# Vision tower with routed experts on one core: work moved around the step from the last token group to the first expert

### What does this kernel compute?

```python
h = tokenize(x)                                   # patches times weights, plus bias
h = h + attention(layernorm(h))                   # 8 heads, over the 32 images at each position
x = layernorm(h)
probs = softmax(x @ switch_w.T + switch_b)
routes, route_probs = argmax(probs), max(probs)
pos = rank of the token among those of its expert
keep = pos < capacity                             # capacity = 1.2 * N / E = 1382
y = buf[e, pos] @ expert_w[e].T + expert_b[e]     # for the kept tokens
out = h + where(keep, y, x) * route_probs
```

### Which lines change?

Five things move. `expert_scales` runs in the last group's step, and its transpose and matmul go to another PSUM buffer and between the query and key products. The last group's unrouted rows are scaled at the start of the placing instead of the end of the tower, and stored from there. The fill of the gather buffers no longer waits for the last store of unrouted rows. ScalarE writes the high parts of the first two experts' weights in one instruction from the raw ones. The low parts are made by VectorE at the start of `experts`, ahead of its first row tile, instead of by GpSimd in `place`.

```diff
@@ tower, TensorE
+            def expert_peaks(part):
+
+                if part == 0:
+                    pe.wait_ge(s["expert_peaked"], 1)
+                    pe.transpose(ac_ps[0:EXPERTS, 0, 0:P], expert_peak[:], ident[:]).then_inc(s["expert_peaks_mm"], 1)
+                else:
+                    pe.wait_ge(s["expert_peaked"], 3)
+                    pe.matmul(ac_ps[:, 1, 0:EXPERTS], sb["ones"][0:EXPERTS, :], peak_diag[:], start=True, stop=True).then_inc(s["expert_peaks_mm"], 1)
...
                 for e in range(DC + 1):
                     query_key(i, e)
+                    if last and e in (1, 2):
+                        expert_peaks(e - 1)
...
                 values(i, (0,))
+                if last:
+                    pe.wait_ge(s["expert_peaked"], 4)
                 content_scores(i, 0)
...
             step(GROUPS - 1, False, True)
-            expert_peaks()
@@ tower, VectorE
                 piece_peak(i)
+                if last:
+                    expert_scales()
...
             take_logits(GROUPS - 1)
-            expert_scales()
             gate_logits(GROUPS - 1)
@@ tower, GpSimd
-                for t in range(TPG):
+                for t in range(TPG if rows_too else 0):
                     pool.tensor_scalar(resid[:, t, :], resid[:, t, :], kept[:, 1, t:t + 1], kept[:, 2, t:t + 1],
                                        ALU.mult, ALU.add).then_inc(s["outd_ready"], 1)
...
-            unrouted(GROUPS - 1)
+            unrouted(GROUPS - 1, False)
@@ tower, SyncE
             store_normed(GROUPS - 1)
-            store_unrouted(GROUPS - 1)
@@ place, SyncE
             sp.wait_ge(sb["h2_stored"], 16 * GROUPS)
+            sp.dma_start(sb["gathered_rows"][:], io["rows"][0:ROW_SLOTS * P, :].rearrange("(p r) n -> p r n", p=P)).then_inc(rows_set, 16)
+            sp.wait_ge(last_rows, TPG)
+            sp.dma_start(io["out"][TOKENS - GTOK:TOKENS, :].rearrange("(t p) n -> p t n", p=P), resid[:]).then_inc(sb["outd_stored"], 16)
+            sp.wait_ge(rows_set, 16)
             sp.wait_ge(sb["outd_stored"], 16 * GROUPS)
-            sp.dma_start(sb["gathered_rows"][:], io["rows"][0:ROW_SLOTS * P, :].rearrange("(p r) n -> p r n", p=P)).then_inc(rows_set, 16)
-            sp.wait_ge(rows_set, 16)
@@ place, ScalarE
                 for c in range(DC):
-                    act.activation(w_up[:, half, c, :], w_raw[:, half, c, :], ACT.Copy, scale=sb["w_scale"][:, 0, half:half + 1]
-                                   ).then_inc(raw_scaled, 1)
-                for c in range(DC):
-                    act.wait_ge(raw_scaled, DC * half + c + 1)
-                    act.activation(w_hi[:, half, c, :], w_up[:, half, c, :], ACT.Copy).then_inc(sb["w_his"], 1)
+                    act.activation(w_hi[:, half, c, :], w_raw[:, half, c, :], ACT.Copy, scale=sb["w_scale"][:, 0, half:half + 1]
+                                   ).then_inc(sb["w_his"], 1)
@@ place, GpSimd
-            for half in range(2):
-                for c in range(DC):
-                    pool.wait_ge(sb["w_his"], DC * half + c + 1)
-                    pool.tensor_sub(w_lo[:, half, c, :], w_up[:, half, c, :], w_hi[:, half, c, :]).then_inc(sb["w_los"], 1)
+            pool.wait_ge(sb["h2_stored"], 16 * GROUPS)
+            for t in range(TPG):
+                pool.tensor_scalar(resid[:, t, :], resid[:, t, :], kept[:, 1, t:t + 1], kept[:, 2, t:t + 1],
+                                   ALU.mult, ALU.add).then_inc(last_rows, 1)
@@ experts, VectorE
+            for half in range(2):
+                for c in range(DC):
+                    split(0, half, c)
             rows_lo(0, 0)
             step(0, True, False)
```

More of the change, by code:

```diff
@@ L368, in tower @@
         gate_scale = buf("gate_scale", [P, 2, TPG])
-        kept = buf("kept", [P, 3, TPG])
+        kept = sb["kept"]
         halves = buf("halves", [P, 2, TPG, 2 * EXPERTS])
@@ L705, in expert_scales @@
                 dve.wait_ge(s["expert_peaks_mm"], 1)
-                link(dve.reduce_max(top_peak[:], turn_ps[0:EXPERTS, 0, 0:P], AX.X))
+                link(dve.reduce_max(top_peak[:], ac_ps[0:EXPERTS, 0, 0:P], AX.X))
                 link(dve.tensor_scalar(peak_diag[:], ident[0:EXPERTS, 0:EXPERTS], top_peak[:], None, ALU.mult))
                 dve.wait_ge(s["expert_peaks_mm"], 2)
-                link(dve.tensor_copy(expert_peak[:], turn_ps[:, 1, 0:EXPERTS]))
+                link(dve.tensor_copy(expert_peak[:], ac_ps[:, 1, 0:EXPERTS]))
                 link(dve.tensor_scalar(exponent[:, 0, :], expert_peak[:].bitcast(I32), 23, None, ALU.arith_shift_right))
@@ L951, in residual, with unrouted @@
                                        ALU.mult, ALU.add).then_inc(s["resid_ready"], 1)
-            def unrouted(g):
+            def unrouted(g, rows_too):
                 hold_until(pool, [(s["gate_p"], g + 1), (s["h2_stored"], 16 * g + 16)], pool_passed)
@@ L971, in step @@
                     coefficients2(i - 1)
-                    unrouted(i - 1)
+                    unrouted(i - 1, True)
                 centre(i)
@@ L1087, in place @@
         code = buf("code", [P, 2, SLOT_TILES])
-        w_up = buf("w_up", [P, 2, DC, D])
         base_ps = ctx.enter_context(nc.psum_tensor("base_ps", [P, D], F32))
         table_ps = ctx.enter_context(nc.psum_tensor("table_ps", [P, (SETS + 1) // 2, D], F32))
-        chain, total_ready, base_mm, table_mm, rows_set, lanes_hot, lanes_coded, slots_hot, raw_scaled = (
-            sem(n) for n in "chain total_ready base_mm table_mm rows_set lanes_hot lanes_coded slots_hot raw_scaled".split())
+        chain, total_ready, base_mm, table_mm, rows_set, lanes_hot, lanes_coded, slots_hot, last_rows = (
+            sem(n) for n in "chain total_ready base_mm table_mm rows_set lanes_hot lanes_coded slots_hot last_rows".split())
         def in_turns(x):
             return x.rearrange("p (s g i) -> p i g s", s=SIDES, g=SETS)
-        w_raw, w_hi, w_lo = sb["w_raw"], sb["w_hi"], sb["w_lo"]
+        w_raw, w_hi, resid, kept = sb["w_raw"], sb["w_hi"], sb["resid"], sb["kept"]
         block = ctx.enter_context(nc.Block())
@@ L1415, in build @@
         hold(whole, "chosen", [P, TILES, EXPERTS])
+        hold(whole, "kept", [P, 3, TPG])
         hold(whole, "counting", [P, EXPERTS, 1 + TPG])
```

### Where does the old version spend its time?

The page is one execution under the profiler, slowest core; times in us unless marked ns, Lnnn a source line. Parts: engine busy times, 40 slices in busy tenths (PEclk is TensorE's granted clock), DMA queues, the critical chain, the costliest instruction groups (busy, mean ns, idle before and its releaser), DMA issues. The chain is left out here.

```text
span 3232.5 us, 75912 instructions
## 1 busy us (share of the span) xinstructions
PE 3117.9 (96%) x29424; PEld 1954.9 (60%) x29424; DVE 1994.5 (62%) x3469; ACT 1229.7 (38%) x1915; POOL 1048.3 (32%) x1874
## 2 busy tenths in 40 slices
PE   4999999999999999999999999999999948999998
PEld 4666666666666666666666666666666634555554
DVE  4465656556565656565656565565656576777776
ACT  2434343434444443434343434344444442222221
POOL 1122222222222222232222222222222225777776
PEclk9999999999999999999999999999999979999999
DMA  4122131313131322222231313131313136257222
GB/s 165 64 83 106 68 116 68 106 68 106 68 106 68 106 74 100 82 91 93 81 107 67 116 68 106 68 106 68 106 69 105 61 124 207 61 158 255 69 63 68
DMA packets 148762, 312.55 MB, mean 97 GB/s; under 512 B 37772, under 2 KB 38412, under 8 KB 146160
## 3 DMA queue, kind: packets, MB, share of 16 engines
q1 hardware_dynamic: 109296, 259.40, 22.8%
q0 software_dynamic: 39424, 52.57, 5.1%
HBM read 219.17 MB, written 178.96 MB: 123 GB/s over the span
## 5 line engine op out<-in xcount | busy, mean ns | idle before, releaser
L422 PE MATMUL turn_ps<-wT_hi,qkv_hi_sb 128*128 128x384 f16 x1536 | 502.8, 327 | 3.6 <-DVE wT_lo L736 1.2
L423 PE MATMUL turn_ps<-wT_lo,qkv_hi_sb 128*128 128x384 f16 x1536 | 502.3, 327 | 0.0
L424 PE MATMUL turn_ps<-wT_hi,qkv_lo_sb 128*128 128x384 f16 x1536 | 501.7, 327 | 0.0
L422 PE MATMUL wide_ps<-tok_hi_sb,x_hi 128*128 128x512 f32 x864 | 357.0, 413 | 10.3 <-DVE x_lo L717 10.3
L717 DVE TENSOR_TENSOR x_lo<-x_raw_sb,x_hi 128x768 fp32r<-128x768 f32 x144 | 139.8, 972 | 345.8 <-ACT x_hi L599 345.8
L424 PE MATMUL wide_ps<-tok_hi_sb,x_lo 128*128 128x512 f32 x864 | 342.4, 396 | 0.0
L423 PE MATMUL wide_ps<-tok_lo_sb,x_hi 128*128 128x512 f32 x864 | 342.3, 396 | 0.0
L620 ACT ACTIVATE kT_sb<-turn_ps,qkv_b_sb,down_sb 64x384 f32<-64x384 f32 x384 | 256.2, 667 | 110.7 <-PE turn_ps L424 106.9
L956 POOL TENSOR_TENSOR kept<-coef,xf_sb 128x3 f32<-128x3 f32 x48 | 9.3, 193 | 851.6 <-DVE xf_sb L772 851.6
L1335 PE MATMUL prod<-w_hi_sb,xT_hi 128*128 128x512 f16 x704 | 267.6, 380 | 0.0
L1336 PE MATMUL prod<-w_lo_sb,xT_hi 128*128 128x512 f16 x704 | 267.6, 380 | 0.0
(11 more groups left out here) (220 smaller groups left out, 6091.6 us busy)
## 6 DMA issues: line engine op xcount, KB each, us to landing
x_raw_sb<-in_patches SPq DMA_DIRECT2D x144, 384.0 KB, 5.2
token_rows<-xf_sb SPq DMA_DIRECT2D x48, 774.0 KB, 5.9
token_rows<-resid_sb SPq DMA_DIRECT2D x48, 768.0 KB, 3.7
out_rows<-resid_sb SPq DMA_DIRECT2D x48, 768.0 KB, 4.0
shift_scratch<-bd SPq DMA_DIRECT2D x48, 384.0 KB, 2.3
bd<-shift_scratch SPq DMA_DIRECT2D x192, 96.0 KB, 2.1
piece<-in_expert_pieces SPq DMA_DIRECT2D x48, 341.5 KB, 3.2
w_raw_sb<-in_expert_wT SPq DMA_DIRECT2D x16, 1024.0 KB, 5.7
```

Of the source, the lines that this page charges most:

```text
L422: pe.matmul(out, a_hi, b_hi, start=first, stop=False)
L423: pe.matmul(out, a_hi, b_lo, start=False, stop=False)
L424: return pe.matmul(out, a_lo, b_hi, start=False, stop=last)
```

### What were the times without the change?

| | of before |
|---|---|
| the profiled execution's own time | 3234.36 us |
| its span | 3232.5 us |
| TensorE busy (PE) | 3117.9 us, 96% |
| VectorE busy (DVE) | 1994.5 us, 62% |
| ScalarE busy (ACT) | 1229.7 us, 38% |
| GpSimd busy (POOL) | 1048.3 us, 32% |
| 2640 to 2660 us: TensorE busy, VectorE busy | 10.15 us, 19.79 us |
| 2660 to 2680 us: TensorE busy, VectorE busy | 5.30 us, 10.47 us |
| 2700 to 2720 us: TensorE busy, VectorE busy | 20.00 us, 13.86 us |

### Faster or slower?

The kernel needs nearly the same time, 0.16% less.

Over 22 executions of each kernel the changed one takes 3226.27 us (3223.01 to 3228.75) and the one before 3231.31 us (3228.77 to 3234.78). The ratio is 0.9984, with a 95% interval of 0.9977 to 0.9990: faster, by 5.0 us, between about 3.2 and 7.4 us. That is 0.16%, within the 0.2% to which the prediction had given a chance of 0.29, and not over it (0.67). The profiled execution took 3228.36 us by its own time; its span is 6.1 us shorter than that of before.

What follows compares the result with a forecast made beforehand. TensorE was taken to set the pace over most of 3232.5 us, VectorE in the serial stretch changed; 0.8 + 2.5 + 4.6 - 0.5 - 0.4 + 0.4 = 7.4 us gave 3223.0 us, range 3220.0 to 3226.5 us.

Steps and rivals of the forecast that it cites:

- VectorE's short instructions: In the placing: six instructions slowed while GpSimd subtracts the low parts, on the chain to the indices; about 4.6 us gained.
- The expert scales out of the tail: At the stage's end: VectorE no longer computes the expert scales before starting the gate logits; about 0.8 us gained.
- The border between tower and placing: Before the placing: VectorE's idle time of 2.98 us shrinks to perhaps 0.5 us; 2.5 us gained.
- The overlap of the rescalings with the placing: At the placing's start: the three rescalings now overlap it and may give back 0.5 us.
- TensorE's two small matmuls: In the last step: TensorE gets two small matmuls; about 0.4 us lost.
- The eight subtractions before the first row tile: On VectorE before the first row tile: about 5.8 us of added work, fitting in its 9.03 us of idle time.
- the next weight load starts later, which may help the first gather a little: Before the first expert product: the later weight load may help the first gather; entered as 0.4 us gained.
- milder way to end slower: The subtractions and the gathers slow each other; no size given, and 0.04 for any slower result.
- The strongest way to end slower: First products at half clock for about five tiles longer: 13 us lost, about 3236 us; 0.04 for any slower result.

### Why was the prediction right in its direction and too high in its size?

The forecast was 3223.0 us, 7.4 us saved; measured are 3226.27 us and 5.0 us saved. Of the 3.3 us between the two times, 0.8 lie in the median of the kernel before, which was 3230.47 us when the forecast was made and 3231.31 us in the comparison. The main cause of the gain is the placing, in which VectorE works out each token's slot: GpSimd's eight subtractions, which make the low parts of the weights, had slowed VectorE's short instructions, six of which took 6.42 us, and 1.74 us once they were gone. That is 4.68 us of the 7.66 us by which the indices are ready sooner. With the subtractions moved to VectorE and nothing else changed but ScalarE's single pass that goes with it, those six took 1.74 us too, and with all else changed but the subtractions left on GpSimd (and ScalarE's two passes with them) five of them took 1.07 to 1.13 us each again. The Trainium skill says in "SBUF — State Buffer", section "SBUF: two separate sides", that VectorE and GpSimd share a port pair, which one of them locks for a whole instruction while the other waits: VectorE takes part in a 2-port mode, or when it reads two SBUF inputs beside a GpSimd instruction that reads SBUF. These traces agree as to the waiting: the five slow instructions took 1.07 to 1.13 us beside subtractions of 1.15 us (1.22 at most in this stretch), and in the kernel before each ended 0.08 to 0.15 us after one of them, while a reduction of 2304 elements beside them took 2.55 us, no more than without them. No row shows the port mode of an instruction.

- The expert scales out of the tail: 0.8 us forecast, 0.69 measured. VectorE now waits for GpSimd's gate scales instead.
- The border between tower and placing: 2.5 us forecast, 2.6 measured; VectorE idles 0.33 us there, where it idled 2.98 us while GpSimd rescaled and the store was issued.
- The overlap of the rescalings with the placing: 0.5 us lost in the forecast, 0.33 measured. The two engines hold each other up: the rescalings take 4.61 us instead of 2.28, all of it in the third, which takes 3.06 us beside VectorE's large multiplication, and that multiplication takes 2.90 us instead of 2.56.
- TensorE's two small matmuls: 0.4 us lost in the forecast, nothing measurable. From the transposition of the last but one group's logits to that of the last it takes 49.36 us before and 49.49 us after; with the weight load held back it is 48.79 us with the matmuls in it, and 48.76 us with the subtractions moved alone, without them, so they are below the spread.
- The eight subtractions before the first row tile: forecast to fit, at 5.8 us; they take 5.39 us, and VectorE is idle for 2.62 us behind them.
- The step that failed is "the next weight load starts later, which may help the first gather a little", entered as 0.4 us gained. The first gather does let TensorE go 4.97 us after its start instead of 5.44. But the load had been issued 0.9 us ahead of the first gather, and now goes 0.11 us behind the start of the second, since it waits for the first four subtractions. The second gather then takes 7.41 us instead of 5.69, and the first product comes 11.75 us after the indices instead of 10.01: 1.74 us lost. TensorE turns the second row tile before it multiplies the first, so the second gather was the one to look at. With the load held back until two tiles were done, the second gather took 5.97 us and the first product came after 10.31 us. With half the subtractions moved behind the first tiles and the load left where it was, the second gather took 7.97 us, although GpSimd's instruction had shrunk from 1.41 to 1.00 us. So it is the load and not VectorE. The prediction's milder way to end slower, that the subtractions and the gathers slow each other, had the right stretch and the wrong partner.
- The strongest way to end slower in the forecast, a half clock for five more tiles (13 us), did not come: the changed kernel had the full clock (1.00 granted) in the fifth and sixth us of the first product.

The load and the gathers slow each other. The DMA views of the stretch behind the indices (operation, KB each, median us to landing), of the changed kernel:

```profile
w_raw_sb<-in_expert_wT SPq DMA_DIRECT2D x1, 1024.0 KB, 6.1
gathered_rows_sb<-token_rows,now POOLq DMA_INDIRECT x6, 6.9
```

and of the kernel before:

```profile
w_raw_sb<-in_expert_wT SPq DMA_DIRECT2D x1, 1024.0 KB, 4.8
gathered_rows_sb<-token_rows,now POOLq DMA_INDIRECT x6, 5.6
```

Both sides land 1.3 us later. With the load held back the six gathers take 5.5 us in the same view. The Trainium skill says in "DMA: Bandwidth & Descriptors", section "Queues, rings and completion order", that each DMA engine takes packets in turn from the queues that have work; the rows fit that, but none of them shows single packets.

Part of the loss came back through the clock: the first row tile's product ran at half clock for a shorter part of its time (0.91 of full clock on average in the third and fourth us, against 0.58 before; a matmul of it starts 0.43 us after the last at half clock and 0.22 at full), which gave 0.66 us up to the third tile. And 0.93 us were lost between there and the end, where TensorE waits 4.7 us for gathers and a row tile's low part instead of 3.8; no run settles what these depend on. The four other traces need 539.33 to 539.76 us for this stretch, also those that hold the whole change but for the load or four of the subtractions, so these 0.93 us aren't shown to be the change's.

The accounts explain the two traces, which lie 6.1 us apart, 1.3 less than the 7.4 us forecast. The load's term alone missed by 2.1 us (0.4 gained against 1.7 lost). Up to the indices 7.66 us came where the terms gave 7.0, and 0.45 us ahead of the stage and 0.66 us of clock came on top, neither of them forecast; that the time still lies inside the range, by 0.2 us, owes something to them. That the medians lie only 5.0 us apart is within their interval, and it isn't explained further.

### What carries over to other kernels?

Where short instructions of VectorE take several times as long as their like, look at what GpSimd does in just those microseconds: moving that work to where VectorE is idle gained 4.68 us of 7.66 here, though the load that it delayed took 1.74 us back. When work moves in front of a load's release, ask which transfer the load will now meet, and follow the transfer that the first dependent instruction really needs, which here was the second gather. In a kernel in which the end of a stage varies by 4 us between traces, a term of 1 or 2 us is measured between two events close together, not in the total.

### What did the runs show of the hardware?

- VectorE's casts and integer operations on 128x144 took 1.07 to 1.13 us beside GpSimd's two-input subtractions, and 0.23 to 0.29 us alone. Each ended within 0.17 us of the end of a subtraction. It works both ways: one of GpSimd's one-input rescalings of 128x512 took 3.06 us beside a multiplication of 128x2304 on VectorE, which itself took 2.90 us instead of 2.56; rescalings that met no such instruction took 0.76 to 0.81 us.
- The second gather instruction on GpSimd took 1.41 us beside VectorE's two-input subtractions and 1.00 us without them; the first, also beside them, took 1.32 us against 1.29, and the third 1.00 against 0.99. The shorter instruction did not make its rows land sooner (7.97 us, against 7.41).
- A 1 MB load issued 0.1 us behind the start of a gather cost that gather 0.9 to 2.0 us (6.87, 7.41 and 7.97 us in three kernels, against 5.97 us with no load near); issued 2.5 us ahead of its start, it cost at most 0.3 us (5.69 and 6.29 us).
- TensorE's first product started at half clock (0.50 granted) in all six traces; three of them had the full clock back for a good part of the next 2 us (0.91, 0.75 and 0.74 granted in the third and fourth us), three hardly or not at all (0.58, 0.50 and 0.50).
